# The last group's first two own values get their bias from VectorE; the last residual and its store in two halves

## The chip, the cores and the metric

One Trainium2 chip with its 8 cores (dies of cores 0 to 3 and 4 to 7). Each core works on 16 of the 128 graphs and shares nothing with the others. The metric is the device time in microseconds of the slowest core, as the median of a few runs.

## The reference, cut to what matters

Two layers of a graph network over `x` (128 graphs, S = 128 nodes, H = 384 features) and a 0/1 adjacency. Only the second layer's end matters here:

```
h = relu(layernorm(x))                               # x after the first layer
u = h h^T / sqrt(H);  attn = softmax(u) * adjacency, divided by its row sum
h_left, h_self, h_right = h W^T + b                  # three products, each with a bias row
ctx = attn[j > i] h_left + diag(attn) * h_self + attn[j < i] h_right
out = x + relu(layernorm(ctx) * gamma + beta)
```

Every product is done in split precision: an operand is cut into a high and a low part, and three matmuls (high x high, high x low, low x high) replace one.

## The kernel before, in words

Each core takes its 16 graphs in 4 groups of 4 (`G = 4`), first through layer 0, then through layer 1 (`l1_phase`). All engines have programs written out by hand; each instruction stands in its engine's queue in program order, and semaphores tie the engines together. Groups 0 to 2 of layer 1 run `iteration(t)`; group 3 runs `last_iteration(t)`, in which work is taken graph by graph so that it drains early. The change lies in that last group.

TensorE's order there is `value_order` (line 1133). With L, R and S for the left, right and own (SELF) values of a graph and ctx for its context product, it is: L0 R0 S0 L1 R1 S1 ctx0 L2 R2 S2 ctx1 L3 R3 ctx2 S3 ctx3. These 16 jobs take turns on four PSUM banks (`psum_jobs`, line 48: job m lies in bank m modulo 4), and `open_bank` (line 1259) makes TensorE wait, before a job's first matmul, until the bank's previous job has been read out:

```
if use > 1:
    pe.wait_ge(empty, use - 1)
```

So ctx0 (job 6) takes the bank of S0 (job 2), S2 (job 9) the bank of S1 (job 5), and ctx1 (job 10) that of ctx0. A value is 9 matmuls (`split_product`, line 1266), a context product 6. In the last group each value has one more matmul ahead of its 9 (line 1302), a row of ones times the split bias, so that PSUM already holds value plus bias.

In the last group the left and right values are read out in two steps: ScalarE copies the high part (`last_high`, line 1432), then VectorE subtracts it from the bank to get the low part (`last_low`, line 1734), and that frees the bank. An own value is read out by a ScalarE copy into the tile `own` (`own_out`, line 1438), and that copy frees its bank. In the groups before, VectorE's `value_out` (line 1545) reads the bank, adds the bias tile and frees the bank.

ScalarE's order around this (lines 1493 on): ..., edges_high(1), own_out(0), last_high(L1), before_centre(1), diagonals(0), last_high(R1), own_out(1), square(0), add_variance(0), last_high(L2), before_centre(2), last_high(R2), own_out(2), diagonals(1), before_centre(3), ... `diagonals` (line 1449) waits for GpSimd, which picks the diagonal of the edges.

VectorE's order: ..., last_low(L1), last_low(R1), before_residual(0), context_out(0), last_variance(0), last_centre(0), last_low(L2), before_residual(1), last_end(0), last_low(R2), last_residual(0), context_out(1), ..., last_low(R3), context_out(2), ..., context_out(3), ..., last_end(3), last_residual(3). `before_residual(i)` (line 1713) waits for GpSimd's affine of the group before; `context_out(i)` (line 1552) needs the own value and the context product of graph i; `last_residual(i)` (line 1728) adds the input rows. The stores of the last group's graphs 0 to 2 go out on SyncE's queue, that of graph 3 on ScalarE's, after `last_final` has counted 4 (line 1527).

Of the kernel before, what the change touches and what calls it, by code (L numbers as in the profile page):

```python
# [29 lines left out]
ALU = mybir.AluOpType  # L30
# [4 lines left out]
G = 4  # L35
# [988 lines left out]
def l1_phase(nc, block, kept, x, x2, adj_t, out):  # L1024
    n_graphs, S, H = x2.shape
    groups = n_graphs // G
    KC = H // P
# [6 lines left out]
    LEFT, RIGHT, SELF = 0, 1, 2  # L1034

    with ExitStack() as ctx:
# [16 lines left out]
        tail_x, tail_c, a1, b1 = kept["xres"], kept["c"][A], kept["a1"], kept["b1"]  # L1053
# [26 lines left out]
        c = [sb(f"c{i}", [P, G, HV]) for i in (0, 1)]  # L1080
# [17 lines left out]
        last_stored, final_stored = kept["last_stored"], kept["final_stored"]  # L1098
# [22 lines left out]
        last_centred, last_scaled = sem("last_centred"), sem("last_scaled")  # L1121
# [135 lines left out]
        @block.tensor  # L1257
        def _(pe):
            def open_bank(job, table):
                bank, full, empty, use = bank_of(job, table)  # L1260
                if use > 1:

                    pe.wait_ge(empty, use - 1)
                return bank, full

            def split_product(out_ap, pairs, first=True):

                last = len(pairs) - 1
                for n, ((l_hi, l_lo), (r_hi, r_lo)) in enumerate(pairs):
                    pe.matmul(out_ap, l_hi, r_hi, start=(first and n == 0), stop=False)  # L1270
                    pe.matmul(out_ap, l_hi, r_lo, start=False, stop=False)  # L1271
                    mm = pe.matmul(out_ap, l_lo, r_hi, start=False, stop=(n == last))  # L1272
                return mm

            def scores(table):

                for half in range(2):
                    bank, full = open_bank(("u", half), table)
                    for i in (2 * half, 2 * half + 1):
                        cut, at = slice(i * S, (i + 1) * S), (i % 2) * 2 * S  # L1280
                        for k in range(KC):
                            mm = pe.matmul(bank[:, at:at + 2 * S].rearrange("p (w j) -> p w j", w=2), ht_hi[:, k, cut],  # L1282
                                           ht_split[:, :, k, cut], start=(k == 0), stop=(k == KC - 1))
                    mm.then_inc(full, 1)

            def turn_cross(t, table):

                for half in range(2):
                    bank, _, _, _ = bank_of(("u", half), table)

                    pe.wait_ge(cross_copied, 2 * t + half + 1)
                    for i in (2 * half, 2 * half + 1):
                        at = (i % 2) * 2 * S + S
                        tr = pe.transpose(bank[:, at:at + S], u_cross[:, i, :], ident[:])  # L1294
                    tr.then_inc(cross_turned, 1)

            def values(t, w, i, table):
                bank, full = open_bank(("val", w, i), table)
                cut = slice(i * S, (i + 1) * S)
                if t == groups - 1:  # L1300
                    pe.wait_ge(bias_split, 1)
                    pe.matmul(bank[:, 0:H], kept["ones"][:], kept["bias_rows"][:, w, :], start=True, stop=False)  # L1302
                split_product(bank[:, 0:H], [
                    ((ht_hi[:, k, cut], ht_lo[:, k, cut]), (w_hi[w][:, k, :], w_lo[w][:, k, :]))
                    for k in range(KC)], t < groups - 1).then_inc(full, 1)

            def context(t, i, table):

                if t < groups - 1:
                    pe.wait_ge(et_lo_ready, t + 1)  # L1310
                    pe.wait_ge(val_lo_ready, val_step(t, RIGHT, i))
                else:
                    pe.wait_ge(sides_ready, i // 2 + 1)
                    for w in (LEFT, RIGHT):
                        _, _, lowered, use = bank_of(("val", w, i), table)
                        pe.wait_ge(lowered, use)
                bank, full = open_bank(("ctx", i), table)
                split_product(bank[:, 0:HV], [
                    ((et_hi[:, w, i, :], et_lo[:, w, i, :]), (val_hi[w][:, i, :], val_lo[w][:, i, :]))
                    for w in (LEFT, RIGHT)]).then_inc(full, 1)  # L1320

            def transposes(t, table):

                pe.wait_ge(z_ready[FRONT], t + 1)
                for k in range(KC):
                    bank, full = open_bank(("ht", k), table)
                    for i in range(G):
                        mm = pe.transpose(bank[:, i * S:(i + 1) * S], xin[:, i, k * P:(k + 1) * P], ident[:])  # L1328
                    mm.then_inc(full, 1)

            def iteration(t):
                table = jobs(t)
                if t >= 1:

                    wait_front(pe, t - 1)
                scores(table)
                if t == 0:
                    kept["last_context"]()

                    pe.wait_ge(*kept["split_done"])  # L1340
                    pe.wait_ge(*kept["scalar_done"])
                    pe.wait_ge(*kept["gpsimd_done"])
                for job in value_order(t):
                    if t < groups - 1 and job == ("ctx", 0):
                        transposes(t, table)
                    if job[0] == "val":
                        values(t, job[1], job[2], table)
                        if job[1:] == (LEFT, 0):
                            turn_cross(t, table)
                    else:  # L1350
                        context(t, job[1], table)

            pe.wait_ge(*kept["vector_done"])
            for t in range(groups):
                iteration(t)

        @block.scalar
        def _(act):
# [62 lines left out]
            def last_iteration(t):  # L1421
                table = jobs(t)
# [15 lines left out]
                def own_out(i):  # L1438
                    bank, full, empty, use = bank_of(("val", SELF, i), table)

                    act.wait_ge(full, use)
                    act.copy(own[:, i, 0:H], bank[:, 0:H]).then_inc(empty, 1)
# [50 lines left out]
                act.wait_ge(out_ready, t - 2)  # L1493
                before_centre(0)
                edges_high(1)
                own_out(0)
                last_high(LEFT, 1)
                before_centre(1)
                diagonals(0)
                last_high(RIGHT, 1)  # L1500
                own_out(1)
                square(0)
                add_variance(0)
                last_high(LEFT, 2)
# [19 lines left out]
                iteration(t)  # L1524
            last_iteration(groups - 1)

            act.wait_ge(last_final, G)
            act.dma_start(out[n_graphs - 1], tail_x[:, G - 1, :]).then_inc(final_stored, 16)

            act.wait_ge(final_stored, 16)  # L1530

        @block.vector
        def _(dve):
# [11 lines left out]
            def value_out(w, i, table):  # L1545
                bank, full, empty, use = bank_of(("val", w, i), table)

                dve.wait_ge(full, use)
                out_buf = own if w == SELF else val[w]
                dve.tensor_tensor(out_buf[:, i, 0:H], bank[:, 0:H], bias[:, w, :], ALU.add).then_inc(empty, 1)  # L1550
# [143 lines left out]
            def last_iteration(t):  # L1694
# [18 lines left out]
                def before_residual(i):  # L1713

                    dve.wait_ge(shifted, groups - 2 + i + 1)
                    dve.wait_ge(x_loaded, 16 * t)
                    done = dve.scalar_tensor_tensor(xin[:, i, :], zc[(t - 1) % 2][:, i, :], 0.0, xin[:, i, :], ALU.max, ALU.add)
                    if i >= G - 2:
                        done.then_inc(out_ready, 1)
# [8 lines left out]
                def last_residual(i):  # L1728

                    dve.wait_ge(last_scaled, i + 1)  # L1730
                    dve.scalar_tensor_tensor(tail_x[:, i, :], c[t % 2][:, i, 0:H], 0.0, tail_x[:, i, :], ALU.max,
                                             ALU.add).then_inc(last_final, 1)

                def last_low(w, i):
                    bank, _, empty, _ = bank_of(("val", w, i), table)

                    dve.wait_ge(val_hi_ready, val_step(t, w, i))
                    dve.tensor_tensor(val_lo[w][:, i, 0:H], bank[:, 0:H], val_hi[w][:, i, 0:H].bitcast(F32),
                                      ALU.subtract).then_inc(empty, 1)
# [23 lines left out]
                last_low(LEFT, 1)  # L1763
                last_low(RIGHT, 1)

                before_residual(0)
                dve.wait_ge(inv_ready[END], t)
                dve.wait_ge(diag_ready, t + 1)
# [4 lines left out]
                before_residual(1)  # L1773
                last_end(0)
                last_low(RIGHT, 2)
                last_residual(0)
                context_out(t, 1, table)
                last_variance(1)
# [14 lines left out]
                last_centre(3)  # L1793
                last_residual(2)
                last_end(3)
                last_residual(3)

            for t in range(groups - 1):
                iteration(t)
# [243 lines left out]
```

## Time and profile before

| what | value |
|---|---|
| median of 3 runs (lowest, highest) | 343.02 us (342.94, 343.06) |
| the profiled execution | 346.07 us |
| its slowest core's span (core 6) | 344.3 us |
| spans of the other cores | 339.4 to 344.1 us |
| busy share of the span: TensorE, VectorE, GpSimd, ScalarE | 97%, 76%, 58%, 51% |

Times in the views are microseconds from the start of a core's span unless marked ns. A view is that of core 6 where no other core is named. PE is TensorE, DVE VectorE, ACT ScalarE, POOL GpSimd, SP SyncE; a name with a q is that engine's queue. A line L1272 is line 1272 of the kernel before. In the names of tiles, `l_pq` are the four PSUM banks spoken of, `l_own` is `own`, `l_c` the context rows, `xres` the tile that the code calls `tail_x`. The last group's work runs from about 310 us to the end.

### The profile page before, as it was taken

The page shows a single profiled execution, that of the slowest core. Times are in us where ns is not written, and L with a number is a line of the kernel's source. Part 1 is how long each engine was busy: PE and PEld are TensorE (multiplying, and loading weights), DVE is VectorE, ACT ScalarE, POOL GpSimd, SP SyncE. Part 2 cuts the span into 40 slices and gives each one's busy share as a digit, 9 for nine tenths or more (in the row PEclk, how much of TensorE's full clock was granted, in tenths as well). Part 3 has the DMA queues.
Part 4 walks back from the last instruction along what each step waited for, and adds up shares of the span by engine and source line. Part 5 has one row for each costly group of instructions (what it writes and reads, how often), then busy time and mean ns, then how long its engine had stood idle before and what let it go on. Part 6 is the DMA issues. An engine that isn't in the chain of part 4 may idle for free.

```text
span 344.3 us, 5306 instructions; the slowest of 8 cores (339.4 to 344.3 us)
## 1 busy us (share of the span) xinstructions
PE 334.4 (97%) x1905; PEld 313.3 (91%) x1905; DVE 262.6 (76%) x559; ACT 175.3 (51%) x353; POOL 199.7 (58%) x242
## 2 busy tenths in 40 slices
PE   8999999999999999999999999999999999999992
PEld 8889889989989989989988988989999999999991
DVE  5766776747563786783867898889899899999786
ACT  2535561735527535535655477457553632744552
POOL 4015553420760596561697641532979999798981
PEclk9988998999998999998999999999999899999998
DMA  7982280020393000029400137421048010053222
GB/s 168 269 238 74 73 227 7 3 61 2 77 90 103 1 0 2 0 94 232 142 0 1 43 95 165 117 87 32 0 141 247 13 30 2 2 184 92 93 91 92
DMA packets 27338, 29.19 MB, mean 85 GB/s; under 512 B 1328, under 2 KB 27056, under 8 KB 27312
## 3 DMA queue, kind: packets, MB, share of 16 engines
q1 hardware_dynamic: 27168, 28.65, 31.2%
q8 instruction: 15, 0.25, 0.3%
q10 hardware_dynamic: 144, 0.20, 0.2%
q14 instruction: 11, 0.09, 0.1%
HBM read 23.34 MB, written 5.51 MB: 84 GB/s over the span
## 4 chain that ended last, share of the span: by engine, by line
PE 93%; DVE 2%; issue 2%; ACT 1%; POOL 1%; POOLq 0%; DVEq 0%; ACTq 0%
PE pp L374 10%; PE pq L374 10%; PE pp L376 10%; PE pp L375 10%; PE pq L376 10%; PE pq L375 10%; PE l_pq L1270 8%; PE l_pq L1271 8%; PE l_pq L1272 8%; PE pp L365 3%; PE pq L438 2%; PE l_pp L1282 2%; PE l_pp L1328 1%; PE l_pp L1294 1%; PE l_pq L1302 0%
## 5 line engine op out<-in xcount | busy, mean ns | idle before, releaser
L668 DVE TENSOR_TENSOR pt_lo<-pp,pt_hi 128x512 fp32r<-128x512 f32 x48 | 32.5, 683 | 29.7 <-ACT pt_hi L481 29.7
L481 ACT CAST pt_hi<-pp 128x512 fp32r<-128x512 f32 x48 | 28.1, 585 | 52.3 <-PE pp L376 52.3
L943 POOL TENSOR_TENSOR val_lo<-val,val_hi 128x384 fp32r<-128x384 f32 x31 | 30.0, 973 | 41.5 <-ACT val_hi L488 40.8
L1270 PE MATMUL l_pq<-kept_w_hi,ht_split 128*128 128x384 f32 x144 | 49.3, 342 | 0.6 <-issue 0.6
L1271 PE MATMUL l_pq<-kept_w_lo,ht_split 128*128 128x384 f32 x144 | 49.0, 340 | 0.0
L1272 PE MATMUL l_pq<-kept_w_hi,ht_split 128*128 128x384 f32 x144 | 49.0, 340 | 0.0
L488 ACT CAST val_hi<-val 128x384 fp32r<-128x384 f32 x32 | 16.1, 514 | 32.3 <-DVE val L681 32.2
L1868 POOL TENSOR_TENSOR l_val_lo<-l_val,l_val_hi 128x384 fp32r<-128x384 f32 x24 | 25.6, 1093 | 9.4 <-ACT l_val_hi L1363 9.4
L1270 PEld LDWEIGHTS l_pq<-kept_w_hi,ht_split 128*128 128x128 f32 x144 | 27.6, 192 | 0.9 <-issue 0.9
L1271 PEld LDWEIGHTS l_pq<-kept_w_lo,ht_split 128*128 128x128 f32 x144 | 27.6, 192 | 0.0
L1272 PEld LDWEIGHTS l_pq<-kept_w_hi,ht_split 128*128 128x128 f32 x144 | 27.6, 192 | 0.0
L916 POOL TENSOR_TENSOR m_right<-adj_n,after 128x512 f32<-128x512 f32 x8 | 11.2, 1394 | 24.6 <-DMA adj_n<-in_adj 24.6
L951 POOL TENSOR_TENSOR eu<-um 128x512 f32<-128x512 f32 x7 | 10.0, 1427 | 25.9 <-DVE um L693 25.9
L681 DVE TENSOR_TENSOR val<-pq,bias 128x384 f32<-128x384 f32 x32 | 17.0, 550 | 7.8 <-PE pq L376 7.8
L376 PE MATMUL pp<-ht_hi_a,kept_w_lo 128*128 128x512 f32 x54 | 21.9, 406 | 0.0
L375 PE MATMUL pp<-ht_lo_a,kept_w_hi 128*128 128x512 f32 x54 | 21.9, 405 | 0.0
L374 PE MATMUL pp<-ht_hi_a,kept_w_hi 128*128 128x512 f32 x54 | 21.9, 405 | 0.0
L375 PE MATMUL pp<-ht_split,w_hi 128*128 128x512 f32 x54 | 21.1, 390 | 0.0
L376 PE MATMUL pp<-ht_split,w_lo 128*128 128x512 f32 x54 | 21.1, 390 | 0.0
L374 PE MATMUL pp<-ht_split,w_hi 128*128 128x512 f32 x54 | 21.0, 389 | 0.0
L527 ACT ACTIVATE c<-c,rsum 128x384 f32<-128x384 f32 x28 | 15.0, 614 | 3.8 <-DVE rsum L708 3.8
L521 ACT COPY c<-pq 128x386 f32<-128x386 f32 x32 | 15.2, 483 | 3.2 <-PE pq L376 1.2
(251 smaller groups left out, 1065.7 us busy)
## 6 DMA issues: line engine op xcount, KB each, us to landing
xres<-in_x SPq DMA_DIRECT2D x4, 768.0 KB, 7.2
xin<-x_scratch SPq DMA_DIRECT2D x4, 768.0 KB, 7.4
xin<-in_x SPq DMA_DIRECT2D x3, 768.0 KB, 9.1
x_scratch<-xres SPq DMA_DIRECT2D x3, 768.0 KB, 4.1
adj_tr<-in_adj_t SPq DMA_DIRECT2D x8, 256.0 KB, 5.0
adj_n<-in_adj SPq DMA_DIRECT2D x8, 256.0 KB, 6.8
l_xres<-x_scratch SPq DMA_DIRECT2D x2, 768.0 KB, 8.8
out<-l_xres SPq DMA_DIRECT2D x2, 768.0 KB, 4.0
```

What stands on the lines that cost most here:

```text
L374: pe.matmul(out, l_hi, r_hi, start=(n == 0), stop=False)
L375: pe.matmul(out, l_hi, r_lo, start=False, stop=False)
L376: mm = pe.matmul(out, l_lo, r_hi, start=False, stop=(n == last))
L481: act.copy(pt_hi[:, m, w, :], bank[:]).then_inc(pt_hi_ready[s], 1)
L488: act.copy(val_hi[:, i, 0:H], val[:, i, :]).then_inc(val_hi_ready[s], 1)
L668: dve.tensor_tensor(pt_lo[:, m, w, :], bank[:], pt_hi[:, m, w, :].bitcast(F32), ALU.subtract).then_inc(empty, 1)
L681: dve.tensor_tensor(val[:, i, :], bank[:, 0:H], bias[:, s, :], ALU.add).then_inc(empty, 1)
L943: pool.tensor_tensor(val_lo[:, i, 0:H], val[:, i, :], val_hi[:, i, 0:H].bitcast(F32), ALU.subtract).then_inc(val_lo_ready[s], 1)
L1270: pe.matmul(out_ap, l_hi, r_hi, start=(first and n == 0), stop=False)
L1271: pe.matmul(out_ap, l_hi, r_lo, start=False, stop=False)
L1272: mm = pe.matmul(out_ap, l_lo, r_hi, start=False, stop=(n == last))
L1868: pool.tensor_tensor(val_lo[w][:, i, 0:H], val[w][:, i, :], val_hi[w][:, i, 0:H].bitcast(F32), ALU.subtract).then_inc(val_lo_ready, 1)
```

## The change

For S0 and S1 the last group's bias matmul is not issued, and their 9 matmuls start the bank themselves. ScalarE's own_out(0) and own_out(1) go; VectorE's `value_out(SELF, 0)` stands right behind last_low(R1), and `value_out(SELF, 1)` right behind last_low(R2). It adds the bias tile and frees the bank. S2 and S3 stay as they were. The very last residual, 128x384, becomes two instructions of 128x192, each of which counts `last_final` up, and the last store becomes two of 192 columns each on ScalarE's queue, each issued when its half has been counted.

```
--- before.py
+++ after.py
@@ -1297,12 +1297,13 @@
             def values(t, w, i, table):
                 bank, full = open_bank(("val", w, i), table)
                 cut = slice(i * S, (i + 1) * S)
-                if t == groups - 1:
+                by_product = t == groups - 1 and not (w == SELF and i < 2)
+                if by_product:
                     pe.wait_ge(bias_split, 1)
                     pe.matmul(bank[:, 0:H], kept["ones"][:], kept["bias_rows"][:, w, :], start=True, stop=False)
                 split_product(bank[:, 0:H], [
                     ((ht_hi[:, k, cut], ht_lo[:, k, cut]), (w_hi[w][:, k, :], w_lo[w][:, k, :]))
-                    for k in range(KC)], t < groups - 1).then_inc(full, 1)
+                    for k in range(KC)], not by_product).then_inc(full, 1)
 
             def context(t, i, table):
 
@@ -1493,12 +1494,10 @@
                 act.wait_ge(out_ready, t - 2)
                 before_centre(0)
                 edges_high(1)
-                own_out(0)
                 last_high(LEFT, 1)
                 before_centre(1)
                 diagonals(0)
                 last_high(RIGHT, 1)
-                own_out(1)
                 square(0)
                 add_variance(0)
                 last_high(LEFT, 2)
@@ -1524,10 +1523,13 @@
                 iteration(t)
             last_iteration(groups - 1)
 
-            act.wait_ge(last_final, G)
-            act.dma_start(out[n_graphs - 1], tail_x[:, G - 1, :]).then_inc(final_stored, 16)
-
-            act.wait_ge(final_stored, 16)
+            for half in range(2):
+                cols = slice(half * H // 2, (half + 1) * H // 2)
+
+                act.wait_ge(last_final, G + half)
+                act.dma_start(out[n_graphs - 1][:, cols], tail_x[:, G - 1, cols]).then_inc(final_stored, 16)
+
+            act.wait_ge(final_stored, 32)
 
         @block.vector
         def _(dve):
@@ -1763,6 +1765,7 @@
                 last_low(LEFT, 1)
                 last_low(RIGHT, 1)
 
+                value_out(SELF, 0, table)
                 before_residual(0)
                 dve.wait_ge(inv_ready[END], t)
                 dve.wait_ge(diag_ready, t + 1)
@@ -1773,6 +1776,7 @@
                 before_residual(1)
                 last_end(0)
                 last_low(RIGHT, 2)
+                value_out(SELF, 1, table)
                 last_residual(0)
                 context_out(t, 1, table)
                 last_variance(1)
@@ -1793,7 +1797,12 @@
                 last_centre(3)
                 last_residual(2)
                 last_end(3)
-                last_residual(3)
+                for half in range(2):
+                    cols = slice(half * H // 2, (half + 1) * H // 2)
+
+                    dve.wait_ge(last_scaled, G)
+                    dve.scalar_tensor_tensor(tail_x[:, G - 1, cols], c[t % 2][:, G - 1, cols], 0.0, tail_x[:, G - 1, cols], ALU.max,
+                                             ALU.add).then_inc(last_final, 1)
 
             for t in range(groups - 1):
                 iteration(t)
```

## Rows read from the trace of the kernel before

**Rows 1.** The page's part 4: shares of the span, by engine.
```profile
PE 93%; DVE 2%; issue 2%; ACT 1%; POOL 1%; POOLq 0%; DVEq 0%; ACTq 0%
```

**Rows 2.** The view of all cores: span and mean granted clock.
```profile
core 3: 341.6 us, clock 0.993
...
core 6: 344.3 us, clock 0.969
```

**Rows 3.** TensorE's timeline, last group: start, us, line, out<-in.
```profile
322.54 0.34 PE L1270 MATMUL l_pq<-l_val_hi,l_et_hi 128*128 128x386 f32 x1
...
327.12 0.34 PE L1302 MATMUL l_pq<-bias_rows,ones 128*128 128x384 f32 x1
...
334.30 0.34 PE L1272 MATMUL l_pq<-l_val_hi,l_et_lo 128*128 128x386 f32 x1
```

**Rows 4.** The chain in order of time: start, us, what.
```profile
334.77 0.63 DVE l_c L1559
...
341.32 0.56 DVE xres L1731
```

**Rows 5.** VectorE's timeline, last group; in brackets the idle time before and its releaser.
```profile
322.26 0.56 DVE L1738 TENSOR_TENSOR l_val_lo<-l_pq,l_val_hi 128x384 fp32r<-128x384 f32 x1 [1.28 <-ACT l_val_hi L1436]
...
323.92 0.62 DVE L1559 SCALAR_TENSOR_TENSOR l_c<-l_own,l_diag,l_pq 128x385 f32<-128x385 f32 x1
...
327.28 0.56 DVE L1717 SCALAR_TENSOR_TENSOR xin<-l_zc,xin 128x384 f32<-128x384 f32 x1 [0.44 <-POOL l_zc L1913]
...
328.46 0.54 DVE L1738 TENSOR_TENSOR l_val_lo<-l_pq,l_val_hi 128x384 fp32r<-128x384 f32 x1
328.93 0.90 DVE L1731 SCALAR_TENSOR_TENSOR xres<-l_c,xres 128x384 f32<-128x384 f32 x1
```

**Rows 6.** VectorE's line 1550: durations in ns, least, median, most.
```profile
L1550 DVE TENSOR_TENSOR l_own<-l_pq,l_bias x12: 542/546/549, 250.9 to 306.6; 128x384 f32<-128x384 f32 x12
```

**Rows 7.** ScalarE's timeline, last group.
```profile
321.17 0.31 ACT L1453 ACTIVATE l_e_diag<-l_e_diag 128x128 f32<-128x128 f32 x1 [0.85 <-POOL l_e_diag L1916]
...
321.77 0.46 ACT L1436 CAST l_val_hi<-l_pq 128x384 fp32r<-128x384 f32 x1
...
327.31 0.48 ACT L1436 CAST l_val_hi<-l_pq 128x384 fp32r<-128x384 f32 x1 [0.60 <-PE l_pq L1272]
```

**Rows 8.** Timelines of VectorE and TensorE at an early wait of TensorE for VectorE.
```profile
10.92 0.69 DVE L656 SCALAR_TENSOR_TENSOR ht_split<-pp,ht_split 128x512 fp32r<-128x512 f32 x1 [0.75 <-ACT ht_split L469]
...
11.76 0.47 PE L374 MATMUL pp<-ht_split,kept_w_hi 128*128 128x512 f32 x1 [0.30 <-DVE ht_split L656]
```

**Rows 9.** Timelines of core 3, VectorE and TensorE.
```profile
320.00 0.56 DVE L1738 TENSOR_TENSOR l_val_lo<-l_pq,l_val_hi 128x384 fp32r<-128x384 f32 x1 [1.29 <-ACT l_val_hi L1436]
...
319.77 0.34 PE L1270 MATMUL l_pq<-l_val_hi,l_et_hi 128*128 128x386 f32 x1
```

**Rows 10.** Windows: length, busy per engine, clock; cores 3, 3, 0, 6, 6, 6.
```profile
334.00:335.00 1.00, 0.69 (x4) 0.36 (x3) 0.96 (x3) 0.33 (x1) 0.55 (x1) 1.00 0.00 0
...
336.00:337.00 1.00, 0.00 (x0) 0.00 (x0) 0.96 (x4) 0.66 (x3) 0.00 (x0) 0.80 0.65 235
...
272.80:274.40 1.60, 0.30 (x3) 0.06 (x1) 1.60 (x6) 1.49 (x3) 1.60 (x2) 1.00 0.00 0
...
337.00:338.00 1.00, 0.46 (x3) 0.13 (x1) 1.00 (x3) 0.00 (x0) 0.22 (x1) 1.00 0.00 0
...
341.00:341.50 0.50, 0.00 (x0) 0.00 (x0) 0.47 (x2) 0.00 (x0) 0.00 (x0) 0.89 0.00 0
...
327.10:337.30 10.20, 10.20 (x60) 10.03 (x58) 8.64 (x17) 5.64 (x17) 8.11 (x10) 1.00 0.21 77
```

**Rows 11.** ScalarE's queue, and DMA issues with KB each and us to landing.
```profile
341.91 0.37 ACTq L1528 DMA_DIRECT2D out<-xres  x1
...
out<-xin SPq DMA_DIRECT2D x1, 576.0 KB, 3.3
...
out<-xres ACTq DMA_DIRECT2D x1, 192.0 KB, 2.0
```

More of the change, by code:

```diff
@@ L1299, in values @@
                 cut = slice(i * S, (i + 1) * S)
-                if t == groups - 1:
+                by_product = t == groups - 1 and not (w == SELF and i < 2)
+                if by_product:
                     pe.wait_ge(bias_split, 1)
@@ L1304, in values @@
                     ((ht_hi[:, k, cut], ht_lo[:, k, cut]), (w_hi[w][:, k, :], w_lo[w][:, k, :]))
-                    for k in range(KC)], t < groups - 1).then_inc(full, 1)
+                    for k in range(KC)], not by_product).then_inc(full, 1)
             def context(t, i, table):
@@ L1495, in last_iteration @@
                 edges_high(1)
-                own_out(0)
                 last_high(LEFT, 1)
@@ L1500, in last_iteration @@
                 last_high(RIGHT, 1)
-                own_out(1)
                 square(0)
@@ L1525, in _ @@
             last_iteration(groups - 1)
-            act.wait_ge(last_final, G)
-            act.dma_start(out[n_graphs - 1], tail_x[:, G - 1, :]).then_inc(final_stored, 16)
-            act.wait_ge(final_stored, 16)
+            for half in range(2):
+                cols = slice(half * H // 2, (half + 1) * H // 2)
+                act.wait_ge(last_final, G + half)
+                act.dma_start(out[n_graphs - 1][:, cols], tail_x[:, G - 1, cols]).then_inc(final_stored, 16)
+            act.wait_ge(final_stored, 32)
         @block.vector
@@ L1764, in last_iteration @@
                 last_low(RIGHT, 1)
+                value_out(SELF, 0, table)
                 before_residual(0)
@@ L1775, in last_iteration @@
                 last_low(RIGHT, 2)
+                value_out(SELF, 1, table)
                 last_residual(0)
@@ L1795, in last_iteration @@
                 last_end(3)
-                last_residual(3)
+                for half in range(2):
+                    cols = slice(half * H // 2, (half + 1) * H // 2)
+                    dve.wait_ge(last_scaled, G)
+                    dve.scalar_tensor_tensor(tail_x[:, G - 1, cols], c[t % 2][:, G - 1, cols], 0.0, tail_x[:, G - 1, cols], ALU.max,
+                                             ALU.add).then_inc(last_final, 1)
             for t in range(groups - 1):
```

## The prediction

> **What bounds the kernel now.** I read the chain of waits by engine first. It is TensorE for 93% of the span [rows 1]: the array is fed without a gap up to the end of its work, and in the last 10.2 us of it 60 matmuls start in 10.20 us, 0.17 us apiece, at a granted clock of 1.00 (the last of [rows 10]). So a matmul taken out is worth 0.17 us as long as nothing else holds TensorE up. Behind its last matmul VectorE has the end: the chain in order of time goes over to VectorE's `context_out(2)` at 334.77 and closes with the last residual, 0.56 us at 341.32, and ScalarE's store [rows 4, 11].
>
> Then I read the timelines of the four engines side by side over the last group, for one question: who frees the PSUM bank that TensorE wants next. Now ScalarE frees the banks of S0 and S1, each soon after the value is complete, and TensorE runs from S1 into ctx0 (322.54) and from R2 into S2 (327.12) with no idle time [rows 3]. With the change VectorE frees them, in its own order: S0's only behind last_low(R1), S1's only behind last_low(R2). VectorE reaches these at 322.26 and 328.46 [rows 5]. Both are about as late as, or later than, the moment at which TensorE wants the bank. That is where the argument turns.
>
> **What is removed.** Two matmuls go from TensorE: 2 x 0.17 = 0.35 us. S0's stands ahead of ctx0 and S1's too, so ctx0 could start at 322.54 - 0.35 = 322.19. Two copies of ScalarE go. This brings nothing: the copy of R1's high part waits behind `diagonals(0)`, which waits for GpSimd (0.85 us idle, then 321.17), and the copy of R2's waits for TensorE itself (0.60 us) [rows 7]. So last_low(R1), which sat idle 1.28 us for that copy [rows 5], stays at 322.26.
>
> **What is added: the wait of ctx0.** VectorE goes from one such op to the next in 328.93 - 328.46 = 0.47 us [rows 5]. So `value_out(SELF, 0)` starts at 322.26 + 0.47 = 322.73; the same instruction took 0.546 us in the groups before [rows 6], and it is done at 323.28. From there to a first matmul: in the early wait VectorE's op ended at 10.92 + 0.69 = 11.61 and the matmul began at 11.76, 0.15 us [rows 8]. ctx0 starts at 323.43, against 322.54: **0.89 us late**, after an idle array of 323.43 - 322.19 = 1.24 us. Behind ctx0 on TensorE's queue stand L2, R2, S2 and everything else. On VectorE itself this op falls into an idle stretch and delays nothing that counts: `context_out(0)` waits for ctx0 now anyway.
>
> **What is added: the wait of S2.** From ctx0's first matmul to S2's first is 327.12 - 322.54 = 4.58 us [rows 3]; S2 could start at 323.43 + 4.58 = 328.01. It can't, as S1's bank is freed behind last_low(R2). Two paths lead there. By R2's data: ScalarE's copy began 327.31 - 327.12 = 0.19 us after the place of S2 and took 0.48 us [rows 3, 7], so it ends at 328.01 + 0.19 + 0.48 = 328.68, and VectorE follows 0.03 us later (as 322.26 after 321.77 + 0.46), at 328.71 [rows 5, 7]. By VectorE's order: `context_out(0)` at 323.92 + 0.89 = 324.81 at the latest, 4.54 us from it to last_low(R2), less the 0.44 us that it idled there for GpSimd (which is then long done): 328.91 [rows 5]. I take the middle, 328.81. Then 0.47 to the next op, 0.55 for `value_out(SELF, 1)`, 0.15 to the matmul: S2 starts at 329.98, **2.86 us late**, after an idle array of 329.98 - 328.01 = 1.97 us. Most of this wait hangs on R2 alone and not on how late ctx0 was: VectorE reads S1 out behind a value that TensorE multiplies after S1, so the array must stop for the whole round trip.
>
> From S2 on TensorE has no slack and no more new waits: S2, S3 and the rest keep their read-outs. ctx2's last matmul (334.30) and with it `context_out(2)` move by the same 2.86 us, and so does VectorE's tail, which is tied to it op by op. On core 3 the same steps come out larger: there last_low(R1) stood at 320.00, 0.23 us behind ctx0's start at 319.77, where on core 6 it was 0.28 us ahead [rows 5, 9]. So its ctx0 is 0.89 + 0.51 = 1.40 us late and its S2 3.37. Which kind of core is the slowest? In the profiled execution it was core 6, at 344.3 with a lower mean clock; the time around the span is 346.07 - 344.3 = 1.77 us, and the median of 343.02 less that is 341.25, about what core 3 showed (341.6) [rows 2]. I take **+3.1 us**, between the two kinds; 2.8 and 3.4 are the two ends. The profiled execution would go from 346.07 to about 349.2; the median, which lies 3.05 us lower, to 346.1.
>
> **The two halves.** A residual of 384 columns takes 0.56 us, the op of 512 columns 0.69 [rows 4, 8]: 1.0 ns a column, so 192 columns take about 0.36 us. The first half is done 0.20 us earlier than the whole was, the second some 0.09 us later. ScalarE's issue takes 0.37 us [rows 11], and the second store can be issued only behind the first: 341.32 + 0.36 + 0.03 + 0.37 = 342.08 in the old time, against 341.91, 0.17 us later. It is a smaller store: 576 KB landed in 3.3 us and 192 KB in 2.0 [rows 11], 3.4 us per MB, so 96 KB less is worth 0.33 us if the line goes on downwards, and nothing if it has levelled off. So the end moves by -0.16 to +0.17 us; the rows don't say which is nearer, and I take 0.
>
> The Trainium skill, in "DMA: Bandwidth & Descriptors", section "Anatomy of one DMA — SWDGE (gpsimd) path", splits a transfer (of another queue than ScalarE's) into a fixed part of about 2 us, which is the wait for the receipt and does not shrink with size, and bytes over 436 GB/s. It speaks against cutting a store in two. By that formula, as an estimate, 96 KB less is worth 0.22 us, and the halves come out at -0.05 us.
>
> Sum: 343.02 + 3.1 + 0 = **346.1 us**, 0.9% slower. A measurement of this kernel tells a change from none at about 0.2%, 0.7 us.
>
> **The rivals.**
>
> *The clock falls in the new gaps.* The granted clock has the levels 1.00 and 0.50 (2.4 and 1.2 GHz) in these rows. On core 3 TensorE stopped at 334.69, and the mean of 0.80 in 336 to 337 says that the clock fell at 336.6, 1.9 us later; on core 6 it stopped at 337.46 and the clock fell at 341.39, 3.9 us later. Against that, core 0 had an idle array of 1.30 us in the middle of the layer and kept 1.00 [rows 10]. The new gaps are 1.2 to 1.75 us and 2.0 us, so the second lies at the edge of what was seen. At worst all 10.2 us behind S2 run at half speed, 10.2 us more; at best nothing. If the clock comes back as fast as it was seen to go, a spell of 1.9 to 3.9 us costs half of that, 1.0 to 2.0, and TensorE has the chain there. Price: about 1.5 us on top, **347.6 us**. For it: eight cores, of which the slowest counts. Against: no row shows a fall while matmuls go on after such a gap. Chance 0.36.
>
> *The first wait is nearly nothing.* If GpSimd's diagonal comes earlier beside a lighter ScalarE and TensorE, last_low(R1) moves up. With 0.89 us gone from ctx0 only the round trip of S2 stays: 0.19 + 0.48 + 0.03 + 0.47 + 0.55 + 0.15 = 1.87 us, behind a place that is 0.35 us earlier: +1.5 us, **344.5 us**. Against: GpSimd's part of the chain has nothing in it that the change touches. Anything between this and the forecast belongs here. Chance 0.08.
>
> *The other side: the banks are free in time.* If VectorE reads S0 and S1 out before TensorE asks, the two matmuls are a plain gain of 0.35 us, with the halves' best 0.5: **342.5 to 342.7 us**. The point from which it decides: `value_out(SELF, 0)` done by 322.19 - 0.15 = 322.04 and `value_out(SELF, 1)` 0.15 us ahead of S2's place. The second would need last_low(R2) ahead of R2's end, which its own wait excludes. For it speaks only that VectorE was idle 1.28 us just ahead of R1 [rows 5]. Chance 0.02, and 0.02 that the two things cancel to within 0.2%.
>
> **How the numbers follow.** Forecast (346.1, its own range 345.6 to 346.6): 0.52. The clock falls: 0.36. A smaller first wait: 0.08. Banks free, or no change: 0.04. The range from 345.4 to 348.0 us holds the forecast, most of the clock's case and the upper part of the smaller wait. Faster by over 0.2%: 0.02; within: 0.02; slower: 0.96.
>
> **What would show it.** In the timeline of TensorE after: an idle stretch of 1.2 to 1.8 us ahead of ctx0 and one of about 2 us ahead of S2, both put down to VectorE's line of `value_out`; L2 and R2 at their old pace between them; `context_out(2)` some 2.9 us later against last_low(R1) than before. The granted clock of the windows behind each gap says whether the first rival holds. The two stores of the end would show ScalarE's issues 0.37 us apart and a last landing within 0.2 us of the old one, counted from `last_end(3)`. The prediction is wrong if TensorE runs into ctx0 or S2 without idle time, or if VectorE's tail does not move with S2.

## The result, and the profile after

The changed kernel takes 348.06 us (median of 5 runs, 347.94 to 348.78), the kernel before beside it 343.06 us. The ratio is 1.0143 (95% interval 1.0126 to 1.0160): 1.4% or 5.0 us slower. The profiled execution took 347.98 us. Of eight cores these three show the two ways in which a core of it is late (all cores: span and mean granted clock):

```profile
core 1: 346.2 us, clock 0.997
...
core 4: 344.3 us, clock 0.993
core 5: 346.0 us, clock 0.989
```

Before, cores without a disturbance stood at about 341 us, as core 3 in [rows 2]. Core 4 is the plain case of after. Core 5 has the same waits and a lower clock. Core 1 has the same waits too and came late to the last group: its last transposes start at 311.76, those of core 4 at 309.77. The change has no part in that, as layer 1's first value matmul (L1270) already stands at 229.17 on core 1 and at 227.19 on core 4, where both kernels are alike. Without it core 5 would be the slowest, at 346.0.

TensorE's timeline of core 1 (start, duration, line, output<-inputs, in brackets the idle time ahead and who ended it), where [rows 3] had ctx0 and S2 without a gap:

```profile
311.76 0.60 PE L1294 MATMUL l_pp<-ident,l_u_cross 128*128 128x128 f32 x4
...
322.33 0.41 PE L1270 MATMUL l_pq<-l_val_hi,l_et_hi 128*128 128x386 f32 x1 [1.60 <-DVE l_own L1552]
...
328.92 0.44 PE L1303 MATMUL l_pq<-bias_rows,ones 128*128 128x384 f32 x1 [1.78 <-DVE l_own L1552]
```

The first line is the last transposes, the second ctx0, the third S2's bias product, its first matmul. L1552 is `value_out`. Both new waits are there, and both are put down to VectorE. Its own timeline on the same core, against [rows 5]:

```profile
321.16 0.56 DVE L1740 TENSOR_TENSOR l_val_lo<-l_pq,l_val_hi 128x384 fp32r<-128x384 f32 x1 [1.28 <-ACT l_val_hi L1437]
321.63 0.55 DVE L1552 TENSOR_TENSOR l_own<-l_pq,l_bias 128x384 f32<-128x384 f32 x1
...
327.18 0.75 DVE L1727 SCALAR_TENSOR_TENSOR l_c<-l_c,l_inv,l_beta 128x384 f32<-128x384 f32 x1
327.85 0.55 DVE L1740 TENSOR_TENSOR l_val_lo<-l_pq,l_val_hi 128x384 fp32r<-128x384 f32 x1
328.32 0.54 DVE L1552 TENSOR_TENSOR l_own<-l_pq,l_bias 128x384 f32<-128x384 f32 x1
...
336.70 0.62 DVE L1561 SCALAR_TENSOR_TENSOR l_c<-l_own,l_diag,l_pq 128x385 f32<-128x385 f32 x1
```

R1's low part waits 1.28 us for ScalarE's copy as before, and `value_out(SELF, 0)` follows 0.47 us later; ctx0 starts 322.33 - 321.63 = 0.70 us after that. Behind L1727 R2's low part has no idle time ahead of it: VectorE is busy, and it is VectorE's order, not R2's data, that sets 327.85. The last line is `context_out(2)`.

The clock is in the windows of core 5 (length; busy time and count of each engine; granted clock; DMA share and GB/s):

```profile
326.00:327.00 1.00, 0.00 (x0) 0.00 (x0) 1.00 (x4) 0.00 (x0) 0.99 (x1) 1.00 0.00 0
327.00:328.00 1.00, 0.87 (x5) 0.87 (x6) 0.54 (x2) 0.00 (x0) 0.93 (x1) 1.00 0.00 0
328.00:329.00 1.00, 1.00 (x6) 1.00 (x5) 0.00 (x0) 0.00 (x0) 0.41 (x1) 0.65 0.50 186
329.00:330.00 1.00, 1.00 (x5) 1.00 (x4) 0.00 (x0) 0.20 (x1) 0.00 (x0) 0.50 0.03 11
330.00:331.00 1.00, 1.00 (x5) 1.00 (x4) 0.00 (x0) 1.00 (x6) 0.00 (x0) 0.50 0.00 0
331.00:332.00 1.00, 1.00 (x6) 1.00 (x5) 0.20 (x1) 0.47 (x1) 0.46 (x1) 0.65 0.00 0
332.00:333.00 1.00, 1.00 (x8) 1.00 (x7) 0.97 (x2) 0.52 (x2) 0.92 (x2) 1.00 0.00 0
```

The second gap ends at 327.13. The clock falls to 0.50 (1.2 GHz) about a microsecond later, while matmuls are running again, and is back at 1.00 (2.4 GHz) by 332. The array is full and slow: in core 5's timeline matmuls of 384 columns start 0.32 us apart there and 0.17 us apart once the clock is back (a window's count includes matmuls that only reach into it). Four other runs, of which only the means of the clock are on record, suggest that this is the common case: in each, the slowest core has a mean clock of 0.988 or 0.989, and 2 to 5 of the 8 cores lie at 0.990 or below; in the runs of before beside the first experiments no core's mean is under 0.993. These are least counts, as a core with a fall can still show a mean of 0.993 (core 5 of the second experiment).

To compare kernels without what a core brings along from earlier, I use one stretch from here on: **from the start of the last transposes on TensorE to the start of `context_out(2)` on VectorE** (core 1 above: 336.70 - 311.76 = 24.94 us). The starts of ctx0, S2 and R1's low part are counted from the same point. In the trace of before S2 is 13.77 (327.12 on core 6, where the transposes start at 313.35).

| kernel (profiled execution) | R1's low part | ctx0 | S2 | stretch | cores with a fall inside |
|---|---|---|---|---|---|
| before, cores 2, 4 to 7 | 8.91 to 8.93 | 9.19 | 13.76 to 13.77 | 21.42 | 0 |
| before, cores 0, 1, 3 | 9.40 to 9.43 | 9.19 | 13.76 to 13.77 | 21.55 to 21.59 | 0 |
| after, 7 cores | 9.38 to 9.44 | 10.55 to 10.61 | 17.15 to 17.20 | 24.91 to 24.98 | 0 |
| after, core 5 | 9.41 | 10.58 | 17.16 | 26.48 | 1 |

So the waits cost 24.95 - 21.55 = 3.4 us, against a core of before with R1's low part late, and the clock 26.48 - 24.95 = 1.5 us on the cores that it strikes. Together 4.9 us, of 5.0 measured. From `context_out(2)` to the last residual it is 6.55 us before and after.

The end, on core 1, against [rows 4, 11] (two lines of the timeline of all engines, one of the DMA issues with KB each and us to landing):

```profile
343.24 0.63 DVE L1804 SCALAR_TENSOR_TENSOR xres<-l_c,xres 128x192 f32<-128x192 f32 x2
343.63 0.85 ACTq L1530 DMA_DIRECT2D out<-xres  x2
```

```profile
out<-xres ACTq DMA_DIRECT2D x2, 96.0 KB, 1.7
```

Half the bytes landed in 1.7 us. On all eight cores it is 1.7 or 1.8 us, and 1.9 or 2.0 for the whole store of before, so a half lands about 0.2 us sooner. The second issue ends at 344.48, 1.24 us behind the start of the last residual, where the one issue of before ended 0.96 us behind it. From the last residual's start to the end of the span it is 346.2 - 343.24 = 2.96 us, before 344.3 - 341.32 = 2.98; over the eight cores 2.95 to 3.03, before 2.91 to 3.04. Gain and loss cancel to within 0.1 us.

### The profile page after: what moved, and what is told of

The parts are those of the page before. It is cut to its first block and busy times, and to the rows that moved or that the text cites. A ratio compares the mean times of both kernels' runs of the same rounds, so it can differ in the third digit from the quotient of the medians.

```text
span 346.2 us, 5302 instructions; the slowest of 8 cores (343.7 to 346.2 us)
## 1 busy us (share of the span) xinstructions
PE 329.9 (95%) x1903; PEld 306.6 (89%) x1903; DVE 266.2 (77%) x562; ACT 174.3 (50%) x351; POOL 198.6 (57%) x242
## 5 line engine op out<-in xcount | busy, mean ns | idle before, releaser
L1270 PE MATMUL l_pq<-kept_w_hi,ht_split 128*128 128x384 f32 x144 | 48.8, 339 | 0.6 <-issue 0.6
L1272 PE MATMUL l_pq<-kept_w_hi,ht_split 128*128 128x384 f32 x144 | 48.4, 336 | 0.0
L1270 PEld LDWEIGHTS l_pq<-kept_w_hi,ht_split 128*128 128x128 f32 x144 | 27.1, 188 | 0.9 <-issue 0.9
L1272 PEld LDWEIGHTS l_pq<-kept_w_hi,ht_split 128*128 128x128 f32 x144 | 27.1, 188 | 0.0
L951 POOL TENSOR_TENSOR eu<-um 128x512 f32<-128x512 f32 x7 | 9.0, 1288 | 24.7 <-DVE um L693 24.7
```

## The experiments

The theory: both waits, and on some cores a fall of the clock behind the second, are the whole loss; the halves and the two removed matmuls are worth nothing. Rivals: the halves cost something; the second array stop alone would be enough; the clock is a by-product that the slowest core doesn't feel; the two matmuls are worth their 0.35 us once nothing waits.

**The halves alone.** Before, with only the last residual and store cut in two:

```
-            act.wait_ge(last_final, G)
-            act.dma_start(out[n_graphs - 1], tail_x[:, G - 1, :]).then_inc(final_stored, 16)
+            for half in range(2):
+                cols = slice(half * H // 2, (half + 1) * H // 2)
...
+                act.wait_ge(last_final, G + half)
+                act.dma_start(out[n_graphs - 1][:, cols], tail_x[:, G - 1, cols]).then_inc(final_stored, 16)
...
-                last_residual(3)
+                for half in range(2):
...
```

> The kernel before with the last residual and its store in two column halves, and nothing else of the change. Theory A (all of the loss is TensorE waiting for two PSUM banks, with the clock's fall behind those waits): the halves are worth -0.16 to +0.17 us, so 342.9 to 343.2 us. Theory B (the second, later store costs a good part of the loss): 344 us or more.

Measured: 343.25 us beside 343.04 before, ratio 0.9998 (0.9986 to 1.0009). The stretch is the old one. The halves are worth nothing.

**The values alone.** The changed kernel with whole residual and store.

```
-            for half in range(2):
...
+            act.wait_ge(last_final, G)
+            act.dma_start(out[n_graphs - 1], tail_x[:, G - 1, :]).then_inc(final_stored, 16)
...
-                for half in range(2):
...
+                last_residual(3)
```

> The changed kernel with the last residual and its store whole again: only the two own values are moved to VectorE. Theory A: all of the loss is here, 347.9 to 348.3 us, TensorE idle 1.6 us ahead of ctx0 and 1.8 us ahead of S2 as in the changed kernel, and 24.9 us from the last transposes to context_out(2) on a core without a fall of the clock, 26.5 us on one with. Theory B: below 347.5 us.

Measured: 347.75 us, ratio 1.0142 (1.0124 to 1.0161), all of the loss. This execution shows three kinds of core beside each other:

```profile
core 0: 342.7 us, clock 0.997
...
core 2: 343.2 us, clock 0.994
core 3: 346.0 us, clock 0.990
```

Core 0 has R1's low part early (8.92): its first gap is 1.12 us, ctx0 10.09, S2 16.69, the stretch 24.45. Core 2 has it late (9.42): 1.61 us, 10.58, 17.18, 24.95. Core 3 has the same gaps as core 2 to 0.01 us, and its clock falls: 26.50. So do those of five more cores (26.39 to 26.51). Equal gaps, and a fall on some: which core it strikes is not in the gaps.

**Both values read early.** The bias products go as in the change, but VectorE reads S0 out ahead of R1's low part and S1 right behind it; no halves.

```
...
                 last_low(LEFT, 1)
+                value_out(SELF, 0, table)
                 last_low(RIGHT, 1)
+                value_out(SELF, 1, table)
```

> As the last one, but VectorE reads S0 right behind last_low(L1), where it sat idle for 1.28 us, and S1 right behind last_low(R1), so that both banks are free before TensorE asks. Theory A: no idle stretch ahead of ctx0 or S2, no fall of the clock, 21.1 to 21.5 us from the last transposes to context_out(2), 342.7 to 343.1 us: what is left is the 0.35 us of two matmuls at best. Theory B' (the two adds cost VectorE time on the path, wherever they stand): 344 us or more.

Measured: 342.88 us, ratio 0.9996 (0.9987 to 1.0005). No gap on any core; ctx0 at 8.81 and the first matmul of ctx2 at 19.69, before at 20.07, 0.38 us earlier. Yet the stretch is 21.55 to 21.57 on 7 of 8 cores, as on the cores of before with R1's low part late; the eighth, with R1's low part early (8.92), has 21.06. What ends it stands on ScalarE and VectorE of core 1:

```profile
330.36 0.53 ACT L1477 ACTIVATE l_zc<-l_zc 128x384 f32<-128x384 f32 x1 [1.34 <-POOL l_zc L1914]
330.79 0.46 ACT L1437 CAST l_val_hi<-l_pq 128x384 fp32r<-128x384 f32 x1
```

```profile
331.28 0.56 DVE L1737 TENSOR_TENSOR l_val_lo<-l_pq,l_val_hi 128x384 fp32r<-128x384 f32 x1 [0.54 <-ACT l_val_hi L1437]
331.76 0.61 DVE L1558 SCALAR_TENSOR_TENSOR l_c<-l_own,l_diag,l_pq 128x385 f32<-128x385 f32 x1
```

ScalarE's `before_relu` (L1477) waits 1.34 us for GpSimd's affine; the copy of R3's high part is queued behind it, R3's low part behind that, and `context_out(2)` behind that on VectorE. On these cores GpSimd's work for the group before ends last, not TensorE.

**The products taken away, ScalarE reading as before.** S0 and S1 get no bias at all; nothing is moved.

```
-                if t == groups - 1:
+                by_product = t == groups - 1 and not (w == SELF and i < 2)
+                if by_product:
...
```

> The kernel before without the bias matmul of S0 and S1, still read out by ScalarE: the bias of these two own values is left out of the result. It prices the two matmuls by themselves. If TensorE's chain ends last in the last group: 342.7 us, 0.35 us less. If GpSimd's chain ends last (before_affine, then before_relu and R3's high part), as on core 3 in the trace of before: 343.0 us, no change.

Measured: 343.12 us, ratio 1.0006 (0.9994 to 1.0017); ctx0 at 8.81, the stretch 21.45 to 21.57; all eight cores have R1's low part late. The two matmuls by themselves are worth nothing, for the same reason.

**The gaps filled.** The changed kernel with 8 matmuls ahead of ctx0 and 9 ahead of S2 whose results nobody reads. The waits stay; the array runs through most of them.

```
...
+                    if t == groups - 1 and job == ("ctx", 0):
+                        fill(8)
+                    if t == groups - 1 and job == ("val", SELF, 2):
+                        fill(9)
```

> The changed kernel, with matmuls whose result nobody reads put into its two gaps: 8 ahead of ctx0 and 9 ahead of S2, into a PSUM bank that is free by then (17 matmuls more work for TensorE). Theory A (the loss is 3.4 us of waiting on every core, and about 1.6 us more on the cores whose clock falls behind a gap): 0.2 to 0.4 us of idle time is left in each gap, the clock stays at 1.00 on all cores, 24.9 us from the last transposes to context_out(2) on each, and 346.2 to 346.7 us, 1.5 us or so faster than the changed kernel with more work in it. Theory C (the slowest cores are slow for another reason, the fall goes with it): 348 us.

Measured: 346.59 us (346.40 to 346.89), ratio 1.0102 (1.0088 to 1.0116): 17 matmuls more, and 1.5 us faster than the changed kernel. TensorE on core 1:

```profile
325.91 1.75 PE L1311 MATMUL l_pp<-kept_w_hi,ht_split 128*128 128x384 f32 x9
327.88 0.45 PE L1303 MATMUL l_pq<-bias_rows,ones 128*128 128x384 f32 x1 [0.21 <-DVE l_own L1561]
```

S2 comes as late as ever (17.19), and 0.2 us of the gap is left. The clock is 1.00 through the whole stretch on every core, which is 24.86 to 24.98 on six of them and 24.5 on the two with R1's low part early. No core's mean is under 0.993. The excess over before is now 346.59 - 343.03 = 3.56 us, about what the waits alone cost.

**Only S0 moved, only S1 moved.** The change for one own value at a time, no halves; the diff is that of S0, and that of S1 has `i == 1` and the lines of graph 1.

```
+                by_product = t == groups - 1 and not (w == SELF and i < 1)
...
-                own_out(0)
...
+                value_out(SELF, 0, table)
```

> Only S0 is moved to VectorE, at its place in the change (behind last_low(R1)); S1 keeps its bias matmul and ScalarE's copy. Theory A: one gap, ahead of ctx0, of about 1.4 us as the trace counts it; 22.9 us from the last transposes to context_out(2), 344.3 to 344.6 us, no fall or on single cores (then up to 346). If the two waits were independent, this and the next one would add up to the 3.4 us.

> Only S1 is moved to VectorE, at its place in the change (behind last_low(R2)); S0 keeps its bias matmul and ScalarE's copy. Theory A: one gap, ahead of S2. By R2's data alone S2 would come at 9.02 + 4.58 + 1.97 = 15.6 us after the last transposes; by VectorE's own order (last_low(R2) stood at 15.6 there on core 3 before, behind its waits for GpSimd) at 15.6 + 0.47 + 0.55 + 0.15 = 16.8. I expect the later: 3.0 us late, a gap of 3.0 us as the trace counts it, the clock falls on most cores, 347.4 to 347.8 us; so the second wait alone costs most of the loss, and the first hides in it. If R2's data decide: 344.9 us, or 346.4 with a fall.

Measured: S0 alone 344.47 us, ratio 1.0043 (1.0030 to 1.0056); S1 alone 348.07 us, ratio 1.0150 (1.0131 to 1.0170). The waits of TensorE on core 1 (who waited <- for whom: us, times, longest), first with S0 alone, then with S1 alone:

```profile
PE l_pq L1270 <- DVE l_own L1550: 1.4, 1, 1.4
```

```profile
PE l_pq L1303 <- DVE l_own L1550: 2.9, 1, 2.9
```

With S0 alone ctx0 stands at 10.57 to 10.60 on seven cores, the stretch is 22.88 to 22.90 there, and no core's clock falls in it. With S1 alone S2 stands at 16.63 to 16.67, only 0.5 us earlier than with both, although ctx0 is 1.5 us earlier (9.04): VectorE's own order leads there, with two waits for GpSimd's affine, of 0.43 and 0.42 us, on the way. The single gap is 2.85 to 2.89 us, and in the profiled execution the clock falls on all eight cores. In another execution four cores have a mean clock of 0.997 or 0.998, so there it probably did not fall on all. Core 1, windows:

```profile
327.00:328.00 1.00, 1.00 (x8) 1.00 (x7) 0.00 (x0) 0.00 (x0) 0.73 (x1) 1.00 0.20 75
328.00:329.00 1.00, 1.00 (x5) 1.00 (x4) 0.00 (x0) 0.20 (x1) 0.00 (x0) 0.50 0.34 121
```

The stretch is 25.76 to 26.17; from S2 on, the changed kernel's undisturbed cores take 24.95 - 17.17 = 7.78 us, which here would make 24.4, so the fall costs 1.3 to 1.7. It costs least, 1.3, on cores 4 and 5, where the clock falls some 0.4 us before the gap is over and the first part of the slow spell meets an idle array. The two waits don't add: 1.3 us of stretch for the first alone, 2.9 for the second alone with the fall left out (24.4 - 21.55), 3.4 for both. The idle array that S2 meets is shorter when ctx0 has already been late.

**Read early, and R3's copy ahead of `before_relu`.** If GpSimd's chain ends last, ScalarE should copy R3's high part before it waits for GpSimd. Once with the early read-outs, once on the kernel before alone.

```
+                last_high(RIGHT, 3)
                 before_relu()
-                last_high(RIGHT, 3)
```

> e3_early with one step of ScalarE's order turned round: R3's high part is copied ahead of before_relu, which waits for GpSimd, instead of behind it. It asks why two matmuls less brought nothing. If GpSimd's chain ended last (theory A): last_low(R3) comes 0.3 to 0.5 us earlier, 21.05 us from the last transposes to context_out(2) instead of 21.55, 342.4 to 342.6 us. If something else held it: 342.9 us as e3_early.

> The kernel before with one edit: in the last group's round R3 ScalarE copies the high part ahead of before_relu; both bias products of the first two own values stay. Theory (TensorE and GpSimd's chain end within 0.5 us of each other, so each alone hides what the other is given): the stretch from the last transposes to the last context ends with TensorE, 21.4 instead of 21.55 us, and the time is 342.9 to 343.0, no change that can be measured. Rival (GpSimd's chain alone decides and TensorE has room): 21.05 us as with both edits, and 342.5.

> Both edits again (the two own values read early by VectorE without bias products, and R3's high part copied ahead of before_relu), beside the one edit alone on the same chip. Theory: the stretch takes 21.05 us and the time is 342.4 to 342.7, 0.1 per cent below the kernel before. Rival (0.5 us of the trace that the time doesn't show, as other cores or other stretches set it): 342.9 to 343.1.

Measured: the two edits together 342.49 us, ratio 0.9991 (0.9979 to 1.0003); a second time, beside the swap alone, again 342.49 us, ratio 0.9992 (0.9982 to 1.0001). The swap alone 342.94 us, ratio 0.9992 (0.9981 to 1.0002), the kernel before at 342.88 there. In the traces the stretch is 21.03 to 21.07 on all cores with both edits and 21.41 to 21.43 with the swap alone. ScalarE on core 1, both edits:

```profile
330.16 0.48 ACT L1437 CAST l_val_hi<-l_pq 128x384 fp32r<-128x384 f32 x1 [1.07 <-PE l_pq L1272]
330.54 0.53 ACT L1477 ACTIVATE l_zc<-l_zc 128x384 f32<-128x384 f32 x1
```

The copy now waits for TensorE, and the two matmuls are worth what they take: 21.42 - 21.04 = 0.38 us. In the stretch that is shown; in the time it is not, since every interval includes 1. With both edits it is the lowest median of these experiments, and no version is shown to beat the kernel before.

## Why the prediction was right, and where not

**The direction and the mechanism** held: VectorE reads each bank out in its own order, TensorE comes to it earlier, and everything behind is late by that much.

**The size of the waits.** For a core with R1's low part late the prediction had ctx0 1.40 and S2 3.37 us late. Measured: 10.58 - 9.19 = 1.39, and 17.17 - 13.77 = 3.40. For the early kind it had 0.89 and 2.86; core 0 of the values-alone kernel shows 10.09 - 9.19 = 0.90 and 16.69 - 13.77 = 2.92. The term that was mis-sized is the one taken between the kinds, +3.1. In the profiled execution of before five of eight cores were of the early kind; after it none is, in the other executions none to two. In each of these other executions the early cores, where there are any, are the ones with the shortest spans (core 0 above: 342.7 us), so the slowest is a late one: 3.4 was the value to take. In the trace of before the slowest core was an early one, at a mean clock of 0.969, and the prediction gave it half the weight. What makes a core early or late stays open.

**The step that failed** is the choice of the forecast over its rival, "the clock falls in the new gaps". The prediction put the forecast of 346.1 us at 0.52 and the rival at 0.36, against it that "no row shows a fall while matmuls go on after such a gap". The filled gaps show that the rival happened: taking the fall away takes away 1.5 us, the price that the rival was given. That the price came out so well is in part luck: it rested on a spell of 1.9 to 3.9 us, read from how long the clock took to fall at the end of the kernel, and on the clock coming back as fast, for which there was no row. The fall needs to strike one core of eight, as the slowest counts; it struck 1 in the profiled execution of the changed kernel and, by the mean clocks, at least 2 to 5 in the other runs. 343.06 + 3.4 + 1.5 = 347.96, measured 348.06. Without the fall it would be about what the filled kernel shows, 346.59, the upper end of the forecast's own range. The whole range ended at 348.0, and the median lies 0.06 us beyond that; the forecast's own sum missed it by 2.0 us, 0.3 in the waits and most of the rest in the fall.

**"Most of this wait hangs on R2 alone"** holds in one half: the wait depends little on ctx0, as S1 alone shows (S2 0.5 us earlier when ctx0 is 1.5 us earlier). But what leads to it is VectorE's queue, the later of the two paths in the working, and not R2's data. In the changed kernel the two are close: on core 1 ScalarE's copy of R2 ends at 327.18 + 0.48 = 327.66, and VectorE comes to R2's low part at 327.85.

**What is removed.** "A matmul taken out is worth 0.17 us as long as nothing else holds TensorE up": the kernel without the two products, and the one that reads early, show no gain clear of noise in the time, and none in the stretch of the late cores. Ending last there is GpSimd's affine, by way of `before_relu`. On the late cores of before it already does, 0.13 us behind TensorE (21.55 against 21.42). ScalarE on core 3 of before:

```profile
330.75 0.53 ACT L1476 ACTIVATE l_zc<-l_zc 128x384 f32<-128x384 f32 x1 [0.97 <-POOL l_zc L1913]
```

The prediction read TensorE's hold on the chain from core 6, an early core, and missed that. The price of the case "banks free in time" (342.5 to 342.7) was too good: with the banks free, and without the halves, it is 342.88.

**The halves** at 0 held in the sum. The second issue ends 0.28 us later (0.17 in the prediction), and a half lands about 0.2 us sooner (0 to 0.33). The Trainium skill's formula, in "DMA: Bandwidth & Descriptors", section "Anatomy of one DMA — SWDGE (gpsimd) path", made the smaller store 0.22 us shorter, as an estimate; the trace agrees on ScalarE's queue, with 1.7 to 1.8 us against 1.9 to 2.0, and the slope of the rows of before (0.33) was too steep.

## What to carry to other kernels

A bank that TensorE reuses must be read out by an engine whose order has the read-out ahead of work that needs a later product; look at the two instructions ahead of it in that engine's queue, not at the engine's share of busy time. Price a new stop of the array twice, as a wait and as a fall of the clock behind it; where the slowest of many cores is the metric, take the later kind of core and the struck core, not the mean. And before a matmul saved is counted as time saved, look for the second chain, on a late core as well as on an early one: here GpSimd's ended 0.13 us behind TensorE's on the late cores.

## What the runs showed of the hardware

- The clock can fall after a stop of the array that is already over, with matmuls running again: on core 5 the gap ended at 327.13 and the clock fell to 0.50 after 328. In the profiled executions, one gap of 0.9 to 1.4 us (S0 alone) brought no fall on any of 8 cores; gaps of about 1.6 and 1.8 us brought one on 1 of 8 cores of the changed kernel and on 6 of 7 of the values-alone kernel (its eighth had gaps of 1.1 and 1.8 us and no fall); one of 2.9 us on 8 of 8. On every struck core the clock stood at 0.50 for between 3 and 4 us, and each fall cost 1.3 to 1.7 us.
- Matmuls that compute nothing can pay: 17 of them, set into waits that were there anyway, made the changed kernel 1.5 us faster.
- The same program has two kinds of core in one execution, 0.50 us apart in when R1's low part starts (8.92 and 9.42), with ctx0 at 9.19 on both.
